# The last norm, the routing, the second expert layer and the store, joined into one stage that runs chunk by chunk

### What does this kernel compute?

```python
# x: [4, 1024, 128]; sa, ca, ga, sb, cb, gb: [4, 1, 128], one set for each of the 4 sequences
x = x + ga * attention1(h)                  # 16 heads, concat @ wo.T
h = _layernorm(x, axis=-1) * (1 + cb) + sb
x = x + gb * ffn1(h)
return x

def ffn1(hidden_states):                    # E = 8 experts, I = 128, K = 2, ALPHA = 1.702, LIMIT = 7.0
    x = hidden_states.reshape(-1, Ht)
    logits = x @ router_weight
    top_vals, top_idx = jax.lax.top_k(logits, K)
    scores = jax.nn.softmax(top_vals, axis=-1)
    w = jnp.zeros((T, E), x.dtype).at[jnp.arange(T)[:, None], top_idx].set(scores)
    gu = jnp.einsum('th,ehf->tef', x, gate_up_proj) + gate_up_proj_bias
    gate = jnp.minimum(gu[..., ::2], LIMIT)
    up = jnp.clip(gu[..., 1::2], -LIMIT, LIMIT)
    glu = gate * jax.nn.sigmoid(gate * ALPHA)
    act = (up + 1.0) * glu
    down = jnp.einsum('tei,eih->teh', act, down_proj) + down_proj_bias
    return jnp.einsum('te,teh->th', w, down)
```

### Which lines change?

In the drain of the attention (the last steps behind its loop) the heads of the first four chunks are scaled by ScalarE, turned, added to x, and their norm statistics taken. All that follows is one stage, without a loop. Its prologue ends the norm of chunks 0 and 1 and the routing of sequence 0. Then come 64 steps, chunk by chunk with the eight experts inside, for which all weights are loaded once into SBUF. At fixed steps among them stand the side jobs: adding the heads of chunks 4 to 7, the square root for the second half, the norm, routing and bias term of the next sequence. ScalarE now takes gate and up out of PSUM (a Relu of LIMIT minus gate, and an Identity) and then applies Silu; VectorE cuts up with a SBUF to SBUF operation, multiplies, and sums straight into x. GpSimd scales the down weights and the down bias by gb/ALPHA and gb beforehand, once for each sequence. The softmax over two is written with Tanh in place of Exp. Each chunk of x is stored when it is finished. The bias term is one matmul for a chunk against a block-diagonal copy of the bias, in place of four.

```diff
-        yT = sb("yT", [P, T])
+        yT = g.yT
...
+            def turn_y(c):
+                pe.wait_ge(scaled, c + 1)
+                pe.wait_ge(exped, HP * 2 * STEPS + EC)
+                for k in range(4):
+                    last = nc.tensor.transpose(ps_s[:, c // 2, c % 2, P * k:P * (k + 1)],
+                                               yT[:, QB * c + P * k:QB * c + P * (k + 1)], g.ident[:])
+                last.then_inc(turned_y, 1)
...
+                if t < g.EARLY:
+                    turn_y(t)
             add_heads(HP, 8, 2)
-            for c in range(NC):
...
+            act.wait_ge(side_done, HP * STEPS + PRE)
             for t in range(LAG):
+                for c in (2 * t, 2 * t + 1):
+                    ys = yT[:, QB * c:QB * (c + 1)]
+                    nc.scalar.activation(ys, ys, ACT.Copy, scale=g.mod[:, 1, 2, c // 2:c // 2 + 1]).then_inc(scaled, 1)
                 move_third(HP, t)
...
+            def add_y(c):
+                v.wait_ge(turned_y, c + 1)
+                xc = g.x[:, 4 * c:4 * c + 4, :].rearrange("p t d -> p (t d)")
+                nc.vector.tensor_tensor(xc, xc, ps_s[:, c // 2, c % 2, :], ALU.add).then_inc(added, 1)
+                v.wait_ge(added, c + 1)
+                for t in range(4 * c, 4 * c + 4):
+                    nc.vector.bn_stats(g.st[:, t, :], g.x[:, t, :]).then_inc(stats, 1)
+                for t in range(4 * c, 4 * c + 4):
+                    v.wait_ge(stats, t + 1)
+                    nc.vector.bn_aggr(g.mv[:, t, :], g.st[:, t, :]).then_inc(aggr, 1)
...
+                if t < g.EARLY:
+                    add_y(t)
             add_wo(HP, 8, 2)
             v.wait_ge(side_done, HP * STEPS + (PRE + 3))
-            for c in range(NC):
...
+            v.wait_ge(aggr, 4 * g.EARLY)
+def stage_tail(nc, g):
+    NK = NC * E1
     with ExitStack() as ctx:
...
+        gu, dn, gub = sb("gu", [P, E1, 2, I1]), sb("dn", [P, E1, D]), sb("gub", [P, E1, 2])
+        dng, gbs = sb("dng", [P, 2, E1, D]), sb("gbs", [P, B, D])
+        db, dbg = sb("db", [TB * E1, 2, 4, D]), sb("dbg", [TB * E1, 2, 2, 4, D])
...
+        E_AT = {c: 2 + 3 * (c - EARLY) for c in range(EARLY, NC)}
+        SQRT_AT = 14
+        N_AT, BIAS_AT = (4, 7), (9, 12)
+        LOGITS_AT, ROUTE_AT, TURN_AT = 9, 11, 6
+        side = side_order()
+        RSTEPS = 9
         @block.sync
         def _(sp):
+            for dst, src in ((wr[:], g.src["wr1"]), (iot[:], g.src["k_iota"][:, 0:E1]), (gub[:], g.src["gub1"])):
+                sp.dma_start(dst, src).then_inc(small_in, 16)
+            sp.dma_start(gu[:, 0], g.src["gu1"][0]).then_inc(gu_in[0], 16)
+            sp.dma_start(dn[:], g.src["dn1"].rearrange("e i d -> i e d")).then_inc(dn_in, 16)
+            for e in range(1, E1):
+                sp.dma_start(gu[:, e], g.src["gu1"][e]).then_inc(gu_in[e], 16)
+            sp.wait_ge(db_set, 1)
+            for t in range(TB):
+                sp.dma_start(db[E1 * t:E1 * (t + 1), t // 4, t % 4, :], g.src["db1"]).then_inc(db_in, 16)
+            for c in range(NC):
+                sp.wait_ge(summed, E1 * (c + 1))
+                sp.wait_ge(side_done, side["bias", c] + 1)
+                sp.dma_start(g.out[QB * c:QB * (c + 1), :].rearrange("(t p) d -> p t d", p=P),
+                             g.x[:, 4 * c:4 * c + 4, :]).then_inc(out_done, 16)
+            sp.wait_ge(out_done, 16 * NC)
         @block.tensor
         def _(pe):
+            def side_free(n):
+                if n:
+                    pe.wait_ge(side_done, n)
+            def turn_y(c):
+                pe.wait_ge(yscaled, c - EARLY + 1)
+                side_free(side["e", c])
                 for k in range(4):
+                    last = nc.tensor.transpose(pss[:, P * k:P * (k + 1)], g.yT[:, QB * c + P * k:QB * c + P * (k + 1)], g.ident[:])
+                last.then_inc(side_mm, 1)
+            def turn_h(c):
+                pe.wait_ge(normed, c + 1)
+                side_free(side["n", c])
                 for k in range(4):
+                    last = nc.tensor.transpose(pss[:, P * k:P * (k + 1)], hn[:, c % 2, k, :], g.ident[:])
+                last.then_inc(side_mm, 1)
+            def score(b):
+                if b == 0:
+                    pe.wait_ge(small_in, 48)
+                else:
+                    pe.wait_ge(w_moved, b)
+                for h in range(2):
+                    pe.wait_ge(side_done, side["n", 2 * b + h] + 1)
+                    for k in range(4):
+                        t = 4 * h + k
+                        last = nc.tensor.matmul(psl[:, E1 * t:E1 * (t + 1)], hT[:, b % 2, h, P * k:P * (k + 1)], wr[:],
+                                                start=True, stop=True)
+                last.then_inc(logits, 1)
+            def turn_w(b):
+                pe.wait_ge(weights, b + 1)
+                nc.tensor.transpose(psl[0:TB * E1, 0:P], wt[:, b].rearrange("p t e -> p (t e)"), g.ident[:]).then_inc(w_turned, 1)
+            def bias(c):
+                b, h = c // 2, c % 2
+                pe.wait_ge(w_moved, b + 1)
+                pe.wait_ge(scaled_db, b + 1)
+                side_free(side["bias", c])
+                nc.tensor.matmul(pss[:], wT[:], dbg[:, b % 2, h].rearrange("p t d -> p (t d)"), start=True, stop=True).then_inc(side_mm, 1)
+            def down(k):
+                c, e = k // E1, k % E1
+                pe.wait_ge(hid_done, k + 1)
+                if k >= 2:
+                    pe.wait_ge(summed, k - 1)
+                pe.wait_ge(scaled_dn, c // 2 + 1)
+                for j in range(4):
+                    last = nc.tensor.matmul(psd[:, k % 2, j, :], hid[:, k % 2, P * j:P * (j + 1)], dng[:, c // 2 % 2, e, :],
                                             start=True, stop=True)
+                last.then_inc(down_mm, 1)
+            turn_h(0)
+            turn_h(1)
+            score(0)
+            for k in range(NK + 2):
+                c, e, b, s = k // E1, k % E1, k // 16 + 1, k % 16
+                if k < NK:
+                    hc = hT[:, c // 2 % 2, c % 2, :]
+                    if c == 0:
+                        pe.wait_ge(gu_in[e], 16)
+                    if e == 0:
+                        pe.wait_ge(side_done, side["n", c] + 1)
+                    if k >= 2:
+                        pe.wait_ge(gate_low, k - 1)
+                    nc.tensor.matmul(psg[:, k % 2, :], gu[:, e, 0, :], hc, start=True, stop=True).then_inc(gate_mm, 1)
+                    if k >= 2:
+                        pe.wait_ge(up_out, k - 1)
+                    nc.tensor.matmul(psu[:, k % 2, :], gu[:, e, 1, :], hc, start=True, stop=True).then_inc(up_mm, 1)
+                if k >= 2:
+                    down(k - 2)
+                if k < NK:
+                    for cc, at in E_AT.items():
+                        if at == k:
+                            turn_y(cc)
+                    if b < B:
+                        for h in range(2):
+                            if s == N_AT[h]:
+                                turn_h(2 * b + h)
+                        if s == LOGITS_AT:
+                            score(b)
+                    if s == TURN_AT:
+                        turn_w(b - 1)
+                    for h in range(2):
+                        if s == BIAS_AT[h]:
+                            bias(2 * (b - 1) + h)
         @block.scalar
         def _(act):
+            def scale_y(c):
+                b = c // 2
+                ys = g.yT[:, QB * c:QB * (c + 1)]
+                nc.scalar.activation(ys, ys, ACT.Copy, scale=g.mod[:, 1, 2, b:b + 1]).then_inc(yscaled, 1)
+            def sqrt(half):
+                act.wait_ge(veps, half + 1)
+                ts = slice(NT // 2 * half, NT // 2 * (half + 1))
+                nc.scalar.activation(sd[:, 1, ts], sd[:, 0, ts], ACT.Sqrt).then_inc(root, 1)
+            def norm(c):
+                act.wait_ge(shifted, c // 4 + 1)
+                if c >= 2:
+                    act.wait_ge(side_mm, side["n", c - 2] + 1)
+                for k in range(4):
+                    t = 4 * c + k
+                    last = nc.scalar.activation(hn[:, c % 2, k, :], g.x[:, t, :], ACT.Identity, bias=sd[:, 3, t:t + 1],
+                                                scale=sd[:, 2, t:t + 1])
+                last.then_inc(normed, 1)
+            def modulate(c):
+                b = c // 2
+                act.wait_ge(side_mm, side["n", c] + 1)
+                if c >= 4:
+                    act.wait_ge(up_mm, E1 * (c - 3))
+                    act.wait_ge(logits, b - 1)
+                nc.scalar.activation(hT[:, b % 2, c % 2, :], pss[:], ACT.Identity, bias=g.mod[:, 1, 3, b:b + 1],
+                                     scale=g.mod[:, 1, 4, b:b + 1]).then_inc(side_done, 1)
+            def half_tanh(b):
+                act.wait_ge(rstep, RSTEPS * b + 2)
+                nc.scalar.activation(col[:, 1, :], col[:, 0, :], ACT.Tanh, scale=0.5).then_inc(tanhs, 1)
+            def move_w(b):
```

(231 more changed lines are left out.)

189 lines of the change are left out of this document (21 added, 168 removed).

### What did one profiled run look like?

One profiled execution on the slowest core, in us unless ns is written; L12 is line 12 of the kernel. 1 busy time (PEld: TensorE's weight loads), 2 busy tenths in 40 slices (PEclk: granted clock), 3 DMA queues, 4 the chain that ended last, 5 costly groups with the idle time before them and its releaser, 6 DMA issues. The chain is left out here.

```text
span 4797.5 us, 94283 instructions
## 1 busy us (share of the span) xinstructions
PE 4251.3 (89%) x31731; PEld 1790.1 (37%) x31733; DVE 4015.3 (84%) x4557; ACT 3591.4 (75%) x4563; POOL 718.6 (15%) x725
## 2 busy tenths in 40 slices
PE   4899999999999999999999997649999999999687
PEld 2233333333333333333333332435555555555454
DVE  6899999999999999999999998446666666666588
ACT  6899999999999999999999996224444444444121
POOL 1100000000000000000000000324444444444100
PEclk7999999999999999999999997669999999999688
DMA  7311111111111111111111111220000000000000
GB/s 222 106 33 38 38 30 34 38 37 29 35 38 35 29 38 38 34 30 38 38 31 33 38 38 42 84 65 3 2 4 3 3 2 4 3 3 3 1 9 22
DMA packets 83099, 162.53 MB, mean 34 GB/s; under 512 B 19116, under 2 KB 40528, under 8 KB 76276
## 3 DMA queue, kind: packets, MB, share of 16 engines
q1 hardware_dynamic: 80900, 156.35, 14.1%
q0 software_dynamic: 2048, 4.21, 0.3%
HBM read 124.75 MB, written 39.96 MB: 34 GB/s over the span
## 5 line engine op out<-in xcount | busy, mean ns | idle before, releaser
L745 ACT ACTIVATE wave<-ps_steps 128x1024 f32<-128x1024 f32 x2560 | 2488.2, 1458 | 1.1 <-PE ps_steps L701 1.1
L783 DVE SCALAR_TENSOR_TENSOR acc<-wave,acur,acc 128x2048 f32<-128x2048 f32 x1024 | 2409.8, 2353 | 49.8 <-ACT wave L745 13.5
L701 PE MATMUL ps_steps<-mrow,kneg 52*128 52x512 bf16 x5120 | 992.1, 384 | 50.9 <-ACT wave L745 50.9
L701 PE MATMUL ps_steps<-mrow,kst 52*128 52x512 bf16 x5120 | 971.4, 376 | 0.0
L701 PE MATMUL ps_steps<-qst,kneg 52*128 52x512 bf16 x5120 | 971.4, 376 | 0.0
L701 PE MATMUL ps_steps<-qst,kst 52*128 52x512 bf16 x5120 | 971.2, 376 | 0.0
L1617 ACT ACTIVATE pr<-ps_s,nb 128x640 f32<-128x640 f32 (+7 forms) x512 | 375.6, 738 | 547.8 <-DVE nb L1661 546.7
L1637 POOL TENSOR_TENSOR pr<-pr,ri 128x640 f32<-128x640 f32 (+7 forms) x512 | 578.4, 1148 | 665.7 <-DVE ri L1666 665.0
L1661 DVE TENSOR_REDUCE nb<-ps_s 128x1 f32<-128x640 f32 (+7 forms) x512 | 363.9, 752 | 373.6 <-PE ps_s L1503 373.6
L701 PEld LDWEIGHTS ps_steps<-mrow,kneg 52*128 52x128 bf16 x5120 | 245.3, 93 | 1043.0 <-ACT wave L745 1025.2
L733 ACT ACTIVATE wt<-acc 128x2048 f32<-128x2048 f32 x257 | 604.0, 2350 | 3.2 <-DVE acc L783 3.2
(11 more groups left out here) (252 smaller groups left out, 2910.7 us busy)
## 6 DMA issues: line engine op xcount, KB each, us to landing
qst<-qs SPq DMA_DIRECT2D x128, 240.0 KB
qst<-qs SPq DMA_DIRECT2D x128, 160.0 KB
qs<-qp SPq DMA_DIRECT2D x60, 256.0 KB, 3.8
qst<-qs SPq DMA_DIRECT2D x128, 80.0 KB
w<-in_w SPq DMA_DIRECT2D x32, 256.0 KB, 3.0
ks<-kp SPq DMA_DIRECT2D x24, 256.0 KB, 3.5
kst<-ks SPq DMA_DIRECT2D x128, 48.0 KB
kneg<-ks SPq DMA_DIRECT2D x128, 48.0 KB
```

The source lines that it names most:

```text
L701: last = nc.tensor.matmul(ps[:, slot[m], a, :], k, q, start=start, stop=stop, skip_group_check=True)
L745: nc.scalar.activation(wave[:, f, qh, :, :], ps[:, slot[m], :, :], ACT.Sin, scale=TURN).then_inc(sines, 1)
L783: nc.vector.scalar_tensor_tensor(out=total, in0=wave[:, f], scalar=acur[:, w, f:f + 1], in1=total, op0=ALU.mult, op1=ALU.add).then_inc(sum ...
```

### How long did it take before?

| what | value |
|---|---|
| median of 3 runs | 4786.15 us (4785.31 to 4790.23) |
| the profiled execution's own time | 4799.35 us |
| its span | 4797.5 us |
| busy over the span: PE, DVE, ACT, POOL | 4251.3, 4015.3, 3591.4, 718.6 us |
| mean granted TensorE clock | 0.953 |
| 4500 to 4530 us: PE, DVE, ACT busy; clock | 20.04, 12.53, 7.62 us; 0.56 |
| 4530 to 4560 us: PE, DVE, ACT busy; clock | 15.36, 13.54, 3.16 us; 0.50 |
| 4682 to 4731 us: PE, DVE, ACT busy; clock | 45.35, 48.12, 11.49 us; 1.00 |
| 4777 to 4797.5 us: PE, DVE, ACT busy; clock | 0.00, 10.65, 0.00 us; 0.50 |

### Faster or slower?

Change in run time: -1.3%.

With the change the kernel takes 4728.86 us (median of 4 runs, 4725.88 to 4732.5), without it 4788.19 us on the same chip. The ratio is 0.9869 with a 95% interval from 0.9856 to 0.9881: 63 us by the ratio, 59 by the two medians, 57 to 69 by the interval. The forecast was 4710 us.

The account below looks back on a forecast made before the run. TensorE should bind the steps at 2.61 us, but the loop through VectorE's sums gives about 2.9. Front -74, steps +10 and end -12 make -76 us, so 4710 us, range 4685 to 4738.

Parts of the forecast that it names:

- three terms of the forecast: Behind the attention: steps start 74 us earlier, the steps take 10 us more, the end takes 12 us less.
- the sum of 76 us: Whole kernel: -74 + 10 - 12, or -76 us, so 4710 us; faster was given 0.97.
- the steps begin 74 us earlier: Stretch between attention and experts: steps start near 4503 us and not 4577, a gain of 74 us.
- What stays ahead of the first cut: Ahead of the first step: one square root, two chunks' norm, eight small logit matmuls and one routing, estimated at 20 us.
- Joining the head sums to the drain: End of the attention: four chunks of head additions join the drain, at an estimated cost of 5 us.
- 12 us less at the end: Behind the last sum: the end falls from 19 to about 7 us, one chunk's last sums and store.
- 211 us of steps: The 64 expert steps: 186 us plus 25 for side jobs, 10 more than before.
- The ring: Expert step: down(k) waits for the sum two steps back, taken after a cut awaiting ScalarE; about 2.9 us, 186 in all.
- ScalarE's three operations: Expert step: ScalarE rises to three operations of about 0.63 us each.
- The side jobs: Among the expert steps: 21 us on TensorE and 30 on VectorE, half of it hidden, add 25 us.
- The way to be slower: Expert steps: in-order queues couple three engines, side jobs stall them; 4.5 us a step, 288 in all, 4787 us; slower 0.02.

### Why the forecast held, and which of its steps was mis-sized

The forecast was 4710 us, from 4685 to 4738; the kernel took 4728.86 us, where it had taken 4788.19. What changed lies behind the second attention and is counted from the attention's last scores. The front up to VectorE's first product fell from 128.8 to 48.7 us, the piece behind the last product from 24.6 to 6.9, and the 64 steps between them grew from 190.2 to 217.6: -80.1 - 17.7 + 27.4 = -70.4 us by the traces, 59 us by the medians (57 to 69 by the interval of the ratio). All three terms of the forecast had the right sign, but each was too small: more was gained in front and at the end, and more was lost in the steps. That these errors nearly cancel, so that the sum of 76 us stands against 70.4 by the traces, is luck.

**The main cause is the front.** It was a sequence of stages in each of which most engines waited, with TensorE near 1.2 GHz (granted clock 0.50 to 0.56 from 4500 to 4560 us of the trace before). Two things ended it. First, jobs moved under work that goes on anyway. When the change's side jobs (heads of four chunks, norm and routing of three sequences) were put ahead of the steps again, with nothing else altered, the front grew by 42.8 us and the steps shrank by only 21.8, and the kernel took 19 us more (21.0 by the trace). So the overlap of these jobs is worth about 20 us: half of what they cost alone is hidden. Second, and larger: even so arranged, the kernel was 44 us faster than before. In that arrangement the front was 91.5 us against 128.8, the end 6.9 against 24.6, and the steps 195.8 against 190.2. The largest single piece of the front's 37 us is the bias term: in the trace before, 30.5 us lie between the finished weights (4542.4) and the last bias copy (4572.9); now it is one matmul for a chunk among the steps. Its price there can be read from two runs: with the other side jobs ahead of the steps, these took 195.8 us, and with all side jobs left out but the first sequence's bias term 186.0, so six chunks of it cost 9.8 us, and eight some 13 by that estimate. Another 3.7 us of the old front (4572.9 to 4576.6) passed until the first expert's weights and biases had come in; the change issues these loads from 4479.7 us on, beside the norm. No run takes the bias term, the early heads or the loads back alone, so the split of the 44 us is read, not tested.

**Point by point.** The forecast had the steps begin 74 us earlier, behind the routing. Counted from the last scores, the first expert matmul before stood at 122.7 us and VectorE's first cut after, behind the routing, stands at 48.0, so 74.7. But these are two different marks. By like marks more was gained: the first product comes 80.1 us earlier, and the first expert matmul 84.8, since TensorE need not wait for the routing and has the matmuls of two steps for gate and up done beside it (from 4488.56 us on; the first cut stands at 4498.70). What stays ahead of the first cut was estimated at 20 us, and from the end of the drain (4477.9) it took 20.8; some 6 us of these are a blocking of VectorE that the forecast did not have (below), so the jobs themselves were dearer in the forecast than in the run. Joining the head sums to the drain was put at 5 us; the last addition of heads into yT starts 26.5 us behind the last scores and not 22.1, so 4.4: right.

The forecast had 12 us less at the end, 19 down to 7. From the last sum to the end it is 2.7 us: the end was sized from a chunk's last sums and store, but the sums belong to the steps as it had counted them, and from the issue of the last store (4721.18 us) to the end it is only 2.7 us. It gave 16.7. Holding all stores back to the end made the last piece 6.5 us longer in the trace, so about 6 of these are the early stores; the rest is the four pairs of wide operations that scale and add, 9.7 us of VectorE in the trace before, which are gone.

The forecast had 211 us of steps, 10 more than before. From the first cut to the last sum they take 222.5, 21 more than the 201.5 from first matmul to last sum before; from first to last product they grew by 27.4, and from first matmul to last sum by 31. This is the step that was mis-sized, and it splits. The ring was right: a plain step was forecast at 2.9 us, since the matmuls down wait for the sums of two steps back, and it takes 2.88. That is hardly less than before, where a plain step took 2.95 us (products at 4692.89 and 4695.84) and the turns of the loop and the filling of the pipeline made up the rest of the 3.15 that the forecast read: with one cut out of PSUM taken off VectorE, a plain step became only 0.07 us shorter. ScalarE's three operations, put at 0.63 us each, took 0.68 to 0.71. Taking the sums one step earlier in VectorE's order, a change of one number, made a plain step 2.61 us, TensorE alone, and the kernel 20 us faster than the change. The side jobs were too cheap: 25 us were forecast, and leaving them out shortens the steps by 31.6. Most of that sits in three places. With a sequence's logits and routing among them, three consecutive steps take 17.1, 16.4 and 16.6 us where plain ones take 8.7, so 24 us more in all. VectorE's products at the first of these places:

```profile
4524.46 0.69 DVE L2043 TENSOR_TENSOR hid<-upc,sil 128x512 f32<-128x512 f32 x1
...
4531.15 0.68 DVE L2043 TENSOR_TENSOR hid<-upc,sil 128x512 f32<-128x512 f32 x1
...
4533.70 0.68 DVE L2043 TENSOR_TENSOR hid<-upc,sil 128x512 f32<-128x512 f32 x1
...
4541.54 0.68 DVE L2043 TENSOR_TENSOR hid<-upc,sil 128x512 f32<-128x512 f32 x1
```

Two of the three steps are long, for different reasons. In the first (6.7 us here, 7.8 and 7.2 in the other two places, together 13 us above plain ones) TensorE itself is full: it has 16 logit matmuls and a bias matmul besides its own, and its granted clock falls (0.59 from 4526 to 4530 us, 0.50 from 4588 to 4590, 0.65 from 4646 to 4650). In the third (7.8, 6.1 and 6.1 us, together 11 above plain ones) the others wait for VectorE, which runs in order: for 3.8 us it does nothing but the routing's small operations (4537.34 to 4541.17), and the product behind them, for which the matmuls down wait, comes that much later. No run takes the two apart, nor the clock's part in the first. The other 5 us of the miss are the filling and emptying of the pipeline around the 64 steps, for which the sum had nothing.

**Sum and time.** -74.7 + 21.0 - 16.7 is -70.4 against the forecast -76. The 11 us between that and the 59 of the medians come with the choice of executions: the traced one of the kernel before took 4799.35 us, 11 above its median, and the traced one with the change 4725.88, 3 below. A second trace of the kernel before had that part 2.8 us shorter than the first, while its attention ended 5.5 us earlier, and ten runs of that same kernel lay between 4784.85 and 4802.67 us. A gain of 67.6 to 70.4 us by the traces and one of 57 to 69 by the times are compatible; that the change slows something ahead of itself is neither shown nor excluded by these runs.

**The way to be slower**, that coupled in-order queues make a step 4.5 us, was real in kind: a step takes 3.45 us on average, 217.6 over 63. It stayed far from the 4.5 that would have eaten the gain.

**A cost that the forecast did not see.** GpSimd's scaling of the weights blocks VectorE. In the prologue three VectorE operations on 8 to 64 elements a partition take 1.97, 2.23 and 2.25 us, each until a GpSimd product of 2.33 us has ended; elsewhere they take 0.15 to 0.20. That is some 6 us. Among the steps two products of VectorE (4561.31 and 4618.51 us) take 2.83 us instead of 0.68 in the same way. With GpSimd held back until the routing's weights were done, the three operations were short again and the front 3.4 us shorter, but the first product of the steps took 2.84 us, and the kernel's time stayed (4729.73 us). The Trainium skill says of the ports that VectorE and GpSimd share, in SBUF — State Buffer, section SBUF: two separate sides, that they are an exclusive lock, between a GpSimd operation and VectorE operations in a 2-port mode or, if the GpSimd operation reads SBUF, VectorE operations with two SBUF inputs: whoever starts first keeps it for the whole instruction. By that rule, the trace agrees: the blocked operations are a subtraction of two SBUF tensors, a cast and a tensor-scalar operation, the blocked products have two SBUF inputs too, and the sums, which read one of their two tensors from PSUM, keep their 1.12 us for four beside a GpSimd product (4558.73 us). FIND_INDEX8 beside a GpSimd product keeps its 0.16 us.

### What carries over to other kernels?

When serial stages are folded into a loop that keeps one engine full, price what is folded in on both: on the full engine itself, clock included, and on the in-order engine that it waits for. Here one step with the logit and bias matmuls in it was 4 to 5 us longer than a plain one on TensorE, and routing held VectorE for 3.8 us at a time, which delayed TensorE by 3 to 5. Before adding such jobs, look which wait ends last in a plain step. If the consumer's release (here the sums two steps back) comes 0.1 us before the producer's next start, there may be a ring without slack, and its order is the cheapest thing to change: one number gave 20 us here. And split a large gain by putting the jobs back in front with nothing else altered: here the overlap of the moved jobs was 20 us of it. The other two thirds came from the rest of the change (bias term, early heads, loads, stores, fewer operations at the end), which would need runs of their own.

### What did the runs show of the hardware?

- TensorE's granted clock also falls inside a full pipeline. Behind 16 logit matmuls of 8 columns (1.69 us) and a bias matmul, the pair of gate matmuls takes 2.00 us in place of 0.86, and the granted clock from 4526 to 4530 us is 0.59, near 1.2 GHz, though TensorE was busy for all 4 us. At the two later places of this kind the clock was 0.50 from 4588 to 4590 us and 0.65 from 4646 to 4650, with TensorE busy throughout as well. The rows of the first:

```profile
4523.68 1.69 PE tpsl L1787 x16
4525.37 1.45 PE tpss L1802 x2
4526.81 2.00 PE tpsg L1829 x2
4528.82 1.17 PE tpsu L1832 x2
```

- A VectorE cut of 128x512 float32 from PSUM took 0.742 us before, from SBUF to SBUF it takes 0.431; the first also added a bias column. With such a column, an operation of the same size from SBUF to SBUF took 0.48 us in the kernel before (heads times gate, yT). The Trainium skill, in VectorE: DVE Perf Modes, section Mode 2×_2P — use both read ports for one tensor, states that a one-source operation can run at two elements a cycle in float32 if its operands lie in SBUF. By that rule, the trace agrees in direction, less in size.
- Small VectorE operations can be recorded with the time of a foreign one: 0.15 us became 1.97 beside a GpSimd product. The maximum beside the median of a group's rows shows it at once (the product of the steps: median 684 ns, maximum 2834).
